# Two value blocks in a row in place of one per key tile, in the attention of an eight-core transformer layer

**Profile.** One profiled execution on the slowest core, in us unless ns is written; L12 is line 12 of the kernel. 1 busy time (PEld: TensorE's weight loads), 2 busy tenths in 40 slices (PEclk: granted clock), 3 DMA queues, 4 the chain that ended last, 5 costly groups with the idle time before them and its releaser, 6 DMA issues. The chain is left out here.

```text
span 736.5 us, 9503 instructions; the slowest of 8 cores (730.4 to 736.5 us)
## 1 busy us (share of the span) xinstructions
PE 675.0 (92%) x3152; PEld 316.0 (43%) x3152; DVE 576.0 (78%) x1059; ACT 409.2 (56%) x785; POOL 140.9 (19%) x152
## 2 busy tenths in 40 slices
PE   0568999999989799999999999999999999878997
PEld 0435666666753462233332323232323222255675
DVE  5998777787636889899999999999999941188973
ACT  2545333334354421777777777777777789734431
POOL 2574344444214500000000000000000000013321
PEclk9687888888888995999999999999999999978999
DMA  8100000000005650003021030300300000000001
GB/s 238 51 0 5 1 0 1 0 2 0 1 2 144 164 143 4 1 2 65 8 51 23 2 66 6 59 16 2 70 2 2 8 2 8 0 1 1 1 15 43
DMA packets 16657, 22.28 MB, mean 30 GB/s; under 512 B 4128, under 2 KB 12448, under 8 KB 16352
## 3 DMA queue, kind: packets, MB, share of 16 engines
q1 hardware_dynamic: 16608, 21.67, 11.6%
HBM read 14.75 MB, written 5.77 MB: 28 GB/s over the span
## 5 line engine op out<-in xcount | busy, mean ns | idle before, releaser
L1279 DVE TENSOR_REDUCE row_max<-ps 128x1 f32<-128x512 f32 x512 | 323.7, 682 | 33.0 <-PE ps L1381 32.2
L1381 PE MATMUL ps<-K,Q 96*128 96x512 bf16 x512 | 196.4, 394 | 4.0 <-DVE row_max L1279 1.7
L1454 PE MATMUL ps<-Q,K 99*128 99x512 bf16 x512 | 169.0, 383 | 0.6 <-DMA Q<-neg_turned 0.6
L1261 ACT ACTIVATE y<-ps 128x512 f32<-128x512 f32 x256 | 132.2, 604 | 58.1 <-PE ps L1454 58.1
L1261 ACT ACTIVATE yT<-ps 128x512 f32<-128x512 f32 x256 | 131.8, 604 | 44.3 <-PE ps L1454 44.3
L905 PE MATMUL ps_gu_f<-w_ffn,zT_f 128*128 128x352 f32 x384 | 139.3, 523 | 1.8 <-ACT zT_f L701 0.9
L1381 PEld LDWEIGHTS ps<-K,Q 96*128 96x128 bf16 x512 | 50.1, 98 | 154.5 <-DVE row_max L1279 94.6
L905 PEld LDWEIGHTS ps_gu_f<-w_ffn,zT_f 128*128 128x128 f32 x384 | 81.8, 219 | 47.2 <-issue 6.5
L1454 PEld LDWEIGHTS ps<-Q,K 99*128 99x128 bf16 x512 | 49.1, 99 | 62.8 <-ACT y L1261 10.1
L1389 PE MATMUL ps<-yT,V 128*32 128x512 f32 x512 | 68.2, 605 | 0.5 <-ACT yT L1261 0.5
L1389 PE MATMUL ps<-y,V 128*32 128x512 f32 x512 | 68.2, 604 | 0.0
(11 more groups left out here) (128 smaller groups left out, 610.1 us busy)
## 6 DMA issues: line engine op xcount, KB each, us to landing
k_parts<-qk_part SPq DMA_DIRECT2D x24, 128.0 KB
K<-k_parts SPq DMA_DIRECT2D x7, 384.0 KB, 5.9
x_res<-in_x SPq DMA_DIRECT2D x2, 1024.0 KB, 11.0
K<-k_parts SPq DMA_DIRECT2D x7, 256.0 KB, 6.5
q_parts<-qk_part SPq DMA_DIRECT2D x12, 128.0 KB
Q<-q_parts SPq DMA_DIRECT2D x7, 192.0 KB, 3.3
out<-x_res SPq DMA_DIRECT2D x4, 256.0 KB, 2.0
Q<-q_parts SPq DMA_DIRECT2D x7, 128.0 KB, 2.4
```

Source lines behind the costliest of these rows:

```text
L1261: nc.scalar.activation(probs[(DUO * kt + c // 2) % PROBS][:, c % 2 * 512:(c % 2 + 1) * 512], ps_s[:, c], ACT.Exp, scale=float(DH) ** -0.5) ...
L1279: nc.vector.tensor_reduce(mx[:, g % SLOTS, kb, qt:qt + 1], ps_b[:, bank, :], AX.X, ALU.max).then_inc(bank_free, 1)
L1381: nc.tensor.matmul(ps_b[:, bank, :], Q[g % SLOTS][0:PRODUCTS, qt * P:(qt + 1) * P], K[g % SLOTS][0:PRODUCTS, at:at + 512], start=True, sto ...
L1454: nc.tensor.matmul(ps_s[:, c], K[g % SLOTS][:, e * S + kt * P:e * S + (kt + 1) * P], Q[g % SLOTS][:, c * 512:(c + 1) * 512], start=True, s ...
```

**Old kernel.**

- time, median of 3 runs: 714.42 us (713.96 to 714.66)
- span of the profiled execution, slowest core: 736.5 us
- spans of the eight cores: 730.4 to 736.5 us
- PE busy: 675.0 us (92%)
- DVE busy: 576.0 us (78%)
- ACT busy: 409.2 us (56%)
- POOL busy: 140.9 us (19%)
- L1389 value matmuls: 68.2 + 68.2 us busy, 605 ns each, 1024 of them
- L1279 row maxima: 323.7 us busy, 682 ns each, 512 of them

**Computes.**

```python
# x: (4, 2048, 256); 16 heads of 16
x = x + 0.5 * ffn(layernorm(x))
x = x + attention(layernorm(x))
x = x + 0.5 * ffn(layernorm(x))

def attention(x, w_qkv, w_out):
    qkv = jnp.einsum('bte,fe->btf', x, w_qkv).reshape(b, t, 3, 16, 16)
    q, k, v = (qkv[:, :, 0], qkv[:, :, 1], qkv[:, :, 2])
    scores = jnp.einsum('bihd,bjhd->bhij', q, k) * 16 ** -0.5
    weights = jax.nn.softmax(scores, axis=-1)
    attn = jnp.einsum('bhij,bjhd->bhid', weights, v)
    return jnp.einsum('btf,ef->bte', concat_heads(attn), w_out)

def ffn(x, w_gate, w_up, w_down):   # fp4_linear quantises both operands in blocks of 16
    h = silu(fp4_linear(x, w_gate)) * fp4_linear(x, w_up)
    return fp4_linear(h, w_down)
```

**Patch.** The value blocks of two key tiles are issued in a row, at every even key tile behind its other products (`MSSMSMSMVV`), and none at odd ones (`MSSMSMSM`). The last two key tiles' blocks stand at the end of the attention. A value block's own matmuls, and the numbers of matmuls, reductions and exponentials, are unchanged.

```diff
--- before.py
+++ after.py
@@ -1104,6 +1104,8 @@
     TURN_AT = MAX_AT + 1
 
     PROBS = 8
+
+    VALUE_TILES = 2
 
     MAXIMA, SCORES, VALUES = "MSV"
     ORDER = "MSSMSMSMV"
@@ -1382,6 +1384,7 @@
                                      K[g % SLOTS][0:PRODUCTS, at:at + 512], start=True, stop=True).then_inc(bank_full, 1)
 
                 def values(g, kt):
+
                     pe.wait_ge(exped, (g * KT + kt + 1) * 4)
                     if kt == 0 and g >= 1:
                         pe.wait_ge(m.o_kept, g)
@@ -1435,8 +1438,9 @@
                         for kind in ORDER:
                             if kind == VALUES:
 
-                                if g * KT + kt >= 1:
-                                    values(*divmod(g * KT + kt - 1, KT))
+                                if kt % VALUE_TILES == 0 and g * KT + kt >= VALUE_TILES:
+                                    for tile in range(g * KT + kt - VALUE_TILES, g * KT + kt):
+                                        values(*divmod(tile, KT))
                                 continue
                             c = count[kind]
                             count[kind] += 1
@@ -1455,7 +1459,8 @@
                                              Q[g % SLOTS][:, c * 512:(c + 1) * 512], start=True, stop=True).then_inc(scored, 1)
                         if g == ND - 1 and kt in PROJECT_AT:
                             project_early(PROJECT_AT.index(kt))
-                values(ND - 1, KT - 1)
+                for kt in range(KT - VALUE_TILES, KT):
+                    values(ND - 1, kt)
 
 
 class Merge(Lead):
```

**Outcome.** Run time went up by 2.5%.

The kernel takes 732.41 us (731.38 to 733.42) against 714.34 (713.96 to 714.66): a ratio of 1.0253, 95% interval 1.0236 to 1.0270. It is 18.1 us slower. The profiled spans don't show the 18.1 us (731.6 against 736.5 us), as TensorE's clock in the first 250 us was granted 0.83 of full speed in the profiled execution of before and 0.95 in that of after. From 300 us to 620 us, in the attention, it was 1.00 in both, so the traces are compared there.

A forecast was written before the change was run, and what follows sets the result against it. The prediction took TensorE to bound the kernel, VectorE close behind. Longer cycles +6 us, transpose and multiply +6.7 and final maximum +1.8 made +14.5; with 2 taken off it forecast 727 us, range 714 to 738.

The forecast's parts named there:

- The main cause: Where key products run: eighth product waits for the fifth maximum, cycle 5.83 us against 5.68; +0.11 us a pair, +6 us.
- The saving on TensorE: In a pair of value blocks: the second needs no switch, 0.86 us, 1.95 for both, a gain of 0.23 us.
- VectorE's other work: In six head pairs, hidden before: transpose 0.71 and multiply 0.41 us each add 6.7 us, final maximum 0.26 adds 1.8.
- All terms of this stage: In the attention with key products: longer cycles +6, transpose and multiply +6.7, final maximum +1.8; sum +14.5 us.
- the ring might drain in the next cycle: Behind cycles with VectorE's other work: longer steps partly drain in the next cycle; 2 us taken off the sum.
- blocks gain nothing there: In the last head pair: ScalarE sets the pace, 4.03 us for eight exponentials, so paired value blocks bring no gain.
- a lower granted clock: On TensorE: the clock may fall too; granted 0.66 in 274 to 286 us, TensorE busy 10.16 of 12; no time given.

**Why the direction and the time came out nearly as predicted, and which term was missed.**

The prediction was 727 us (714 to 738), 12.5 more than before, slower with 0.81; measured were 732.41, 18.1 more. The direction was right, and so was the cause where key products run. One term of the sum was put at zero, the stretch where ScalarE sets the pace, and it measured 6.6 us in the traces, 5.5 of them in the last head pair.

A key product here is one of TensorE's four matmuls a key tile from which VectorE reduces row maxima; it needs one of three PSUM banks (the ring). A score is one of the four matmuls a key tile on which ScalarE takes the exponential, each in its own bank. A value block is the four f32 matmuls of a key tile by V. A cycle is two key tiles, a head pair eight cycles.

- **The main cause.** Each pair of value blocks keeps TensorE from key products, and those of two key tiles, eight, must all be issued ahead of it although the ring holds three. VectorE needs 0.62 us for each, so the eighth waits for the fifth reduction. It started 3.62 us behind the first, forecast as 3.6 + 0.07, in place of 3.27; a cycle of two key tiles took 5.80 us, forecast as 5.75 to 5.83, against 5.69 with single blocks. With VectorE's other work it made a head pair 1.98 us longer, 11.9 us in six of them. That is shown, not only argued: with the maxima taken over half of the columns the eighth product came at 3.27 us and the cycle fell to 5.44 us. There two blocks in a row made a head pair 1.85 us shorter than single ones (43.63 against 45.48), where with full maxima they made it 1.98 us longer (47.50 against 45.52).
- **The saving on TensorE was real.** The prediction put a second block, with no switch of operand form, at 0.86 us, and two at 1.95 us with the switch. The trace has 1.86 us from the first block's start to the next product, and 0.09 us ahead of it. The bf16 products stand 0.22 us apart in both traces, at a granted clock of 1.00. The Trainium skill, page "TensorE: Matmul & The Clock Gate", section "Back-to-back issue gap", gives about 216 ns for 512 columns as the gap of an isolated matmul and about 131 ns as the sustained one. This stream is sustained and keeps to the first figure; the measurement decides.
- **VectorE's other work lost its cover.** The transpose and the multiply of the normalising and the final maximum were to add 0.71, 0.41 and 0.26 us to a head pair. Their cycles were 0.55, 0.28 and 0.30 longer than the others, less for the first two: the next reduction starts 0.63 us behind the transpose's start (364.64 to 365.27) and 0.33 us behind the multiply's (370.98 to 371.31), before their rows of 0.71 and 0.42 us end. The 0.30 of the maximum also holds a small transpose of 0.24 us, which the forecast left out. With single blocks the same steps left these head pairs at 45.52 us. All terms of this stage came to 14.5 us in the forecast, 2 of which were taken off because the ring might drain in the next cycle; six head pairs measured 11.9 us, without the first one's part. The size was near, but in part by luck: nothing drains in the next cycle, which takes 5.79 us behind the one with the multiply (376.03 to 381.82), as long as any other. What made the sum smaller is that the steps themselves cost less.
- **The step that failed: "blocks gain nothing there".** The forecast saw that ScalarE sets the pace in the last head pair and put the change at zero there. It should have asked the same question as for VectorE: how much work has ScalarE in hand while TensorE is away? It is four score banks, about 2.0 us of exponentials. From the start of the last score ahead of the blocks to ScalarE's start on the first one behind them it is 2.6 us: 0.22 for that score, 1.95 for the blocks, and 0.43 from the next score's start to its exponential. ScalarE was through with its stock 1.9 us into this. It idled 0.70 us each time, two key tiles took 4.73 us against 3.93, and the last head pair from its first to its last normalising transpose took 41.75 us against 36.24. The four key tiles ahead of it have no key products either, as these run four key tiles ahead, and they lost 1.1 us more. With pairs in the last head pair alone that stretch was 41.76 us with the head pairs before it back at 45.52, so it is that head pair's own. With its exponentials over half of the columns the stretch took 35.06 us with pairs, less than the 35.52 of single blocks.
- **The new waits did not lower the clock.** The prediction feared a lower granted clock from TensorE's waits. From 300 to 620 us the clock was 1.00 (2.4 GHz) in both traces, with TensorE busy 311.8 of 320 us after the change and 319.4 before. It was lowered only at the start of the attention, and there in both: 0.66 and then 0.55 before, 0.70 and 0.68 after.
- **The signature in the profile** is VectorE's row of one reduction chain, `x8 [0.87 <-PE ...]`, in place of `x4 [0.31 <-PE ...]`: longer runs and a longer hole, with TensorE waiting for VectorE ahead of the fifth, the seventh and the eighth product. The Trainium skill, page "Perfetto Trace Analysis", section "Optimization Strategy", says that the same gap repeating on the engine that should be saturated can mean that there isn't enough SBUF or PSUM for the next tile. The trace agrees: TensorE waits in each cycle for one of the three PSUM banks of its eight key products, 0.35 us in all.
- **What stays open.** With one key product put between the two blocks the cycle took 5.87 us, no better, since seven of the eight products still came ahead of the first block. A deeper ring was not tried: three banks of key products, four of scores and one of the value sums use all eight. The traces give 18.5 us where the times give 18.1, and in them the first part of the attention, where the clock was lowered differently, could not be compared.

**What to carry to other kernels.**

Putting blocks of one kind together saves a switch on the producer (0.23 us here) but doubles the burst of the other work and the hole behind it. Count for every consumer how much it has in hand, banks times the time for one, against the length of the hole, and how much must be produced in a burst against the depth of its ring. Do so in each stage, also where another consumer sets the pace; an engine that is the bottleneck there loses every microsecond by which the hole outlasts its stock.

Read the slack of the second busiest engine over one cycle and not as a share: VectorE's 0.31 us a tile had been hiding nearly all of 2.1 us of normalising (0.71 + 0.23 + 0.41 + 0.70) for each head pair.

**What the runs showed of the hardware.**

Row maxima from PSUM that have their input ready start 0.62 us apart in runs of four (2.54 us) and 0.61 in runs of eight (4.93 us), though each one's row is 0.68 us long; so a run of n is n - 1 spacings and one length, and the row's mean overstates what one costs.

Four f32 value matmuls of 32 columns each, on their own quarters of the array, take 0.86 us behind others of their kind (1.86 us for eight of them less 1.00 for four), and 1.09 us between bf16 products: the switch in and out costs 0.23 us.
